# Cross-attention, attention and experts on one core: the order of the first loads and copies, and the way of the first four heads into their stacks

## The chip, the cores and the metric

The kernel runs on one core of one Trainium2 chip. The metric is device time in microseconds (us) of one execution; the median of several is compared. Less is better.

## The reference, cut to what matters

Four batches of 512 tokens of width 256 go through two stages. Stage A is attention of 16 heads of width 16 from the normalised tokens to a context of the same size; stage B is a small transformer layer: causal attention with rotated queries and keys (16 query heads, 4 key heads), then a mixture of 8 experts with 2 per token.

```python
x = x + tanh(g_xattn) * xattn(ctx, ctx, layernorm(x), mask)    # stage A
x = x + tanh(g_ffn) * ffn(layernorm(x))                        # stage B, then experts

def xattn(values, keys, query, mask):    # Wq, Wk, Wv are 16 x 16, shared by the heads
    energy = einsum("nqhd,nkhd->nhqk", query @ Wq.T, keys @ Wk.T)
    attn = softmax(where(mask == 0, -1e20, energy) / 16)
    return einsum("nhql,nlhd->nqhd", attn, values @ Wv.T) @ Wo.T + bo
```

## The kernel before, in words

**Units.** `attention_phase` (L100 to L1275) works through eight units: 0 to 3 are stage A of batches 0 to 3, 4 to 7 stage B. `expert_phase` comes after all of them. A unit has 16 steps, four to each group of four heads. In a step TensorE makes four score tiles of 128 queries by 512 keys, in two pairs of PSUM banks (L1220), and VectorE reads each pair once to get the row maxima (`TENSOR_REDUCE`, L1052). After four steps a group's maxima are split into two bf16 parts, transposed, gathered by ScalarE (L779, L785) and sent by SyncE with two small DMAs (L490, `max_rows`) into two rows of the query stack. Six steps behind its first score, TensorE makes the same scores transposed (`score_k`, L1236); they include the two rows, so they wait for that DMA. ScalarE takes the exponential (L771), and one step later TensorE multiplies with the values (L1256).

**Stacks.** The scores are made in bf16 from operands split into three bf16 parts. Per unit a query stack and a key stack hold six combinations of parts, 16 rows each: 96 rows, 16 heads, 512 tokens. Row 96 is the mask's bias, rows 97 and 98 the maxima; `constant_rows` (L219) sets rows 96 to 98 to ones in five stacks and to given values in one, with six DMAs of three partitions each. The parts are made with the head's dimension in the partitions (`key_parts`, `q_parts`: three parts, two halves c). To get 96 rows out of them, SyncE spills them to DRAM (`spill`, L377: three DMAs for the keys, six for the queries) and loads them back in the other layout (`stack`, L394). For unit 0 heads 0 to 3 are loaded first and the other twelve afterwards (`late_stacked`, waited for at step 4, L1204).

**Preparing a batch (`prep_a`).** Keys: mask (L880 or L531), product with the context (L884 or L535), then copy, subtract, copy, subtract to the three parts (L706, L894 for batch 0 on VectorE; L546, L550 for the others on GpSimd). Queries: moments of x on VectorE (L834, L838), reciprocal deviation on GpSimd (L540, L541), normalised rows on VectorE (L849), transposes on TensorE (L1134) copied out by ScalarE (L697), a projection with the folded weights (L1146), and again copy, subtract, copy, subtract (L717, L872, L723, and L903 for batch 0 or L563).

**Order of the work.** Each engine has its own instruction stream, and runs it in order. The streams come from one hand-written plan (L287 to L303): `run(c, beside(...))` gives, for each unit, the step at which a named piece starts; in each engine's own table (`schedule`) the piece has offsets in steps. `run(-1, ...)` is the lead-in before unit 0, without scores. A DMA belongs to the stream of the engine that issues it, and a wait ahead of it holds back all that follows in that stream. In the lead-in SyncE issues x, mask, context, `ident`, `bd_q`, `bd_k` of batch 0 and the values' context (L366 to L375, L439), then x of batch 1 once VectorE has normalised batch 0, then spills and stack loads. ScalarE issues the four constants of the second weight fold and the six `constant_rows` ahead of its first copy (L678 to L681), and in unit 0, once the first scores are there, all 18 constants for later stages (L683 to L687). The first fold (L1108) needs `bd_q` and `bd_k`. Batch 1's preparation (`prep_a` 1) is in the lead-in too: its transposes and projections stand ahead of unit 0 in TensorE's stream.

## Time and profile before

| | |
|---|---|
| median of 3 runs | 830.12 us (829.32 to 832.12) |
| the profiled execution | 831.13 us, span of its instructions 829.3 us |
| mean granted TensorE clock | 0.945 |
| busy: TensorE, VectorE, ScalarE, GpSimd | 84%, 61%, 50%, 33% of the span |
| DMA | 89.88 MB, mean 108 GB/s |

Engines in the rows below: PE is TensorE, PEld its weight loads, DVE VectorE, ACT ScalarE, POOL GpSimd; SPq, ACTq and POOLq are the DMA issues of SyncE, ScalarE and GpSimd. Times are from the start of the span. Brackets at the end of a row give the idle time ahead of it and what ended it. `w` is any tile that lies over the expert weights' memory (stacks, parts, the values); a row with xN stands for N instructions of a kind in a row.

### The profile page before, as it was taken

Reading aid. Unit: us, or ns where it says so; the run is one execution under the profiler, and the core shown is the slowest. Engines: PE = TensorE matmul, PEld = TensorE weight load, DVE = VectorE, ACT = ScalarE, POOL = GpSimd, SP = SyncE. Lnnn points to the kernel's source line nnn. Section 1 sums busy time; section 2 is a strip of 40 time slices with the busy share of each in tenths; the row PEclk is TensorE's granted clock in tenths of the full one; section 3 lists DMA queues with packets and bytes.
Section 4 is the critical chain, followed back from the end, with each engine's and each line's share of the span. In section 5 each row is a group of like instructions: output and inputs, shape, how many; then the busy total and the mean of one; then the engine's idle time right before and its main releaser. Section 6 shows DMA issues by size and latency. Waiting matters only on the chain. (4 is left out here: it accounts for less than half of the span.)

```text
span 829.3 us, 13793 instructions
## 1 busy us (share of the span) xinstructions
PE 696.0 (84%) x4664; PEld 415.3 (50%) x4665; DVE 506.5 (61%) x956; ACT 418.3 (50%) x836; POOL 271.1 (33%) x361
## 2 busy tenths in 40 slices
PE   0466999789989989999898988873399999999992
PEld 0211222223323323545553544523399999999992
DVE  2356798589899888689776775726533333333330
ACT  1223878466666667556555564530344444444430
POOL 3343254122322412314211201201345555555542
PEclk9999999999999999999999998956599999999996
DMA  8799346511921610625745523511023223332321
GB/s 147 220 299 284 115 147 189 169 52 44 242 67 32 182 55 9 191 71 164 207 154 170 157 75 106 178 53 51 22 39 51 45 46 51 51 45 46 50 38 19
DMA packets 48284, 89.88 MB, mean 108 GB/s; under 512 B 9207, under 2 KB 33787, under 8 KB 47071
## 3 DMA queue, kind: packets, MB, share of 16 engines
q1 hardware_dynamic: 34346, 63.66, 26.8%
q0 software_dynamic: 10944, 22.97, 13.0%
q10 hardware_dynamic: 2948, 2.66, 1.2%
q8 instruction: 26, 0.43, 0.2%
q14 instruction: 20, 0.16, 0.1%
HBM read 54.86 MB, written 34.15 MB: 107 GB/s over the span
## 5 line engine op out<-in xcount | busy, mean ns | idle before, releaser
L771 ACT ACTIVATE probs<-score_k 128x512 f32<-128x512 f32 (+3 forms) x512 | 246.0, 512 | 177.4 <-PE score_k L1240 90.6
L1052 DVE TENSOR_REDUCE neg_max<-score_q 128x2 f32<-128x1024 f32 (+3 forms) x256 | 256.4, 1016 | 80.1 <-PE score_q L1223 45.7
L1236 PE MATMUL score_k<-w 99*128 99x512 bf16 (+3 forms) x384 | 140.6, 366 | 22.0 <-DMA w<-max_rows 17.6
L1220 PE MATMUL score_q<-w 97*128 97x512 bf16 (+3 forms) x384 | 143.3, 380 | 9.6 <-DVE neg_max L1052 9.2
L1463 PE MATMUL up<-h_t,up_weights 128*128 128x128 f32 x1248 | 147.6, 277 | 0.0
L1463 PEld LDWEIGHTS up<-h_t,up_weights 128*128 128x128 f32 x1248 | 144.5, 194 | 0.1
L1220 PEld LDWEIGHTS score_q<-w 97*128 97x128 bf16 x384 | 37.9, 101 | 116.5 <-DVE neg_max L1052 62.4
L1591 DVE TENSOR_TENSOR g_t<-up,silu 128x512 f32<-128x512 f32 x39 | 27.0, 691 | 102.7 <-ACT silu L1500 102.7
L1494 ACT ACTIVATE up_weights<-w 128x2048 f32 x39 | 74.4, 1911 | 17.5 <-issue 10.0
L1500 ACT ACTIVATE silu<-up 128x512 f32<-128x512 f32 x39 | 23.3, 597 | 112.1 <-PE up L1463 112.1
L1407 POOL DMA_INDIRECT out<-y,rows_o x39 | 62.6, 1604 | 50.5 <-DVE y L1597 49.6
L1236 PEld LDWEIGHTS score_k<-w 99*128 99x128 bf16 x384 | 38.1, 99 | 74.5 <-ACT probs L771 27.2
L1472 PE MATMUL y_bank<-w,g_t 128*128 x312 | 73.7, 380 | 0.0
L1256 PE MATMUL pv<-probs,w 128*32 128x512 f32 x512 | 70.5, 624 | 0.0
L662 POOL TENSOR_TENSOR packed<-turned,rec 128x256 f32<-128x256 f32 x32 | 21.1, 661 | 133.2 <-DVE rec L1078 133.1
L1472 PEld LDWEIGHTS y_bank<-w,g_t 128*128 128x128 f32 x312 | 56.3, 191 | 6.2 <-issue 0.2
L1240 PE MATMUL score_k<-mask_kq,ident_bf 128*128 128x128 bf16 x256 | 58.5, 230 | 0.0
L1223 PE MATMUL score_q<-mask_qk,ident_bf 128*128 128x128 bf16 x256 | 57.3, 224 | 0.0
L1236 PE MATMUL score_k<-qb_stack,kb_stack 99*128 99x512 bf16 (+3 forms) x128 | 41.9, 333 | 12.3 <-DMA qb_stack<-max_rows 11.8
L1256 PE MATMUL pv<-probs,vb 128*32 128x128 f32 (+3 forms) x512 | 50.5, 469 | 0.4 <-ACT probs L771 0.4
L1398 POOL DMA_INDIRECT h<-normed_d,rows_i x39 | 39.5, 1013 | 31.2 <-POOL rows_i L1396 31.2
L1220 PE MATMUL score_q<-kb_stack,qb_stack 97*128 97x128 bf16 (+3 forms) x128 | 39.7, 310 | 2.4 <-DVE neg_max L1052 2.4
(197 smaller groups left out, 813.9 us busy)
## 6 DMA issues: line engine op xcount, KB each, us to landing
w<-in_w POOLq DMA_DIRECT2D x24, 512.0 KB, 5.1
w<-ka_d SPq DMA_DIRECT2D x3, 1536.0 KB, 9.5
w<-qa_d SPq DMA_DIRECT2D x3, 1536.0 KB, 10.7
x<-in_x SPq DMA_DIRECT2D x8, 512.0 KB, 7.0
ka_d<-w SPq DMA_DIRECT2D x4, 768.0 KB, 3.7
qa_d<-w SPq DMA_DIRECT2D x8, 384.0 KB, 5.4
qb_d<-w SPq DMA_DIRECT2D x8, 384.0 KB, 3.2
w<-qb_d SPq DMA_DIRECT2D x2, 1536.0 KB
```

What stands on the lines that cost most here:

```text
L771: nc.scalar.activation(probs[:, e % PT_QUADS, i, q0:S], score_k[n % SK_BUFS][:, q0:S], ACT.Exp, scale=SCALE[is_b(cc)]).then_inc(exp_done, 1)
L1052: nc.vector.tensor_reduce(neg_max[:, h // GH, (h - 1) % GH * NT + t:h % GH * NT + t + 1:NT], score_q[pair % SQ_PAIRS][:, :, 0:width], AX.X ...
L1220: ins = nc.tensor.matmul(bank[:, 0:width], stacks(c)[0][0:ROWS_MAX, h, t * P:(t + 1) * P], stacks(c)[1][0:ROWS_MAX, kv(c, h), 0:width], st ...
L1223: ins = nc.tensor.matmul(bank[:, width - P:width], ident_bf[:], mask_qk[:], start=False, stop=True)
L1236: ins = nc.tensor.matmul(score_k[n % SK_BUFS][:, q0:S], stacks(cc)[1][0:ROWS_EXP, kv(cc, h), kt * P:(kt + 1) * P], stacks(cc)[0][0:ROWS_EX ...
L1240: ins = nc.tensor.matmul(score_k[n % SK_BUFS][:, q0:q0 + P], ident_bf[:], mask_kq[:], start=False, stop=True)
L1256: ins = nc.tensor.matmul(pv[STRIP * h:STRIP * (h + 1), q0:S], (vb[(cc - B) % VB_BUFS] if is_b(cc) else va)[:, kt, kv(cc, g * GH + h), :], ...
L1398: nc.gpsimd.indirect_dma_start(h[i][:], None, normed_d[:], bass.IndirectOffsetOnAxis(rows_i[i][:], 0)).then_inc(gathered[i], 16)
L1407: nc.gpsimd.indirect_dma_start(a["out"], bass.IndirectOffsetOnAxis(rows_o[i][:], 0), y[i][:], None, compute_op=ALU.add).then_inc(added, 16)
L1463: ins = nc.tensor.matmul(bank[:, f, :], up_weights[:, 1 - i, c, w * FF + f * P:w * FF + (f + 1) * P], h_t[:, 1 - i, c, :], start=c == 0, s ...
L1472: ins = nc.tensor.matmul(y_bank[i][:], g_t[:, i, f, :], w2[:, down_expert, f, :], start=f == 0, stop=f == NF - 1)
L1494: nc.scalar.activation(up_weights[:, i, :, :], w13[:, bass.ds(e, 1), :, :].squeeze(1), ACT.Copy).then_inc(up_weights_done, 1)
```

## The change

It reorders the lead-in, splits pieces of the preparation of batch 1 into three, and gives unit 0's first four heads another way into their stacks.

- **First loads.** SyncE issues `ident`, `bd_q`, `bd_k` ahead of mask and context. ScalarE issues the six `constant_rows` after the mask has landed, and the four fold constants after the context has.
- **First four heads.** `stack_first` copies 16 partitions and two heads per DMA straight from the parts to the stack, six DMAs per stack and pair of heads. Heads 0 and 1 are issued by SyncE, heads 2 and 3 by GpSimd (keys) and ScalarE (queries). TensorE waits for the first pair at step 0 and for the second at step 2. The spills stay, for the other twelve heads; the query half c = 1 is spilled by ScalarE.
- **Bias row.** SyncE spills it early and loads it into row 96 right after the first key copies and a wait for the constant rows.
- **Batch 1.** Moments and normalised rows (`next_rows`) come right after batch 0's keys, VectorE's moments ahead of batch 0's query subtraction, GpSimd's part ahead of the values. The keys (`next_keys`) come at the end of the lead-in; the projections and query parts (`next_queries`) in steps 2 to 4 of unit 0.
- **Constants.** The 18 constants are issued by SyncE in four quarters at steps 6 to 9 of unit 0; the pieces `gates` and `empty_rows` that use them move from unit 0 to the first steps of unit 1. Batch 2's preparation in unit 0 starts at step 6, not 5.

```diff
     run(-1, beside((0, "fold_queries", 0), (0, "load_x", 0), (0, "load_context", 0), (0, "prep_a", 0),
-                   (3, "load_x", 1), (5, "load_context", 1), (5, "stack_a", 0), (0, "load_va", 0),
-                   (8, "spread_va", 0), (8, "prep_a", 1), (9, "fold_rest", 0)))
-    run(0, beside((2, "load_consts", 0), (13, "gates", 0), (0, "load_x", 2), (3, "load_context", 2),
-                  (5, "prep_a", 2), (4, "stack_a", 1), (9, "load_va", 1), (12, "load_x", 3),
-                  (14, "load_context", 3), (15, "empty_rows", 0)))
-    run(1, beside((0, "prep_a", 3), (9, "load_va", 2), (0, "spread_va", 1), (STACK_AT, "stack_a", 2), (10, "end_a", 0)))
+                   (1, "spill_bias", 0), (1, "load_x", 1), (1, "load_va", 0), (4, "first_keys", 0),
+                   (4, "next_rows", 1), (7, "fold_rest", 0), (8, "first_queries", 0), (8, "load_context", 1),
+                   (8, "first_spill", 0), (8, "spread_va", 0), (9, "stack_a", 0), (12, "next_keys", 1)))
+    run(0, beside((0, "load_x", 2), (2, "next_queries", 1), (3, "load_context", 2), (5, "stack_a", 1),
+                  (6, "prep_a", 2), (9, "load_va", 1), *((6 + n, "load_consts", n) for n in range(4)),
+                  (12, "load_x", 3), (14, "load_context", 3)))
...
+def stack_first(eng, stack_t, parts, runs, low, done):
+    for slot, part, count, step in runs:
+        for n in range(count):
+            eng.dma_start(stack_t[HD * (slot + n):HD * (slot + n + 1), NC * low:NC * (low + 1), :],
+                          parts[low::P // HD, part + n * step, :, :]).then_inc(done, 16)
+def spill(eng, slots, parts, runs, done):
+    for slot, part, count, step in runs:
+        of = (parts[:, part:part + count, :, :] if step else
+              parts[:, part:part + 1, :, :].to_broadcast([parts.shape[0], count, parts.shape[2], S]))
+        eng.dma_start(slots[slot:slot + count].rearrange("i p c t -> p i c t"), of).then_inc(done, 16)
...
     def load_context(b):
         wait(sp, bias_row_done, b)
         wait(sp, key_done, b)
-        sp.dma_start(mask_i, a["mask"][b].partition_broadcast(P)).then_inc(mask_in, 16)
-        sp.dma_start(ctx_t[:], a["ctx_t"][b]).then_inc(ctx_t_in, 16)
         if b == 0:
             for dst, name in first_consts:
                 sp.dma_start(dst, a[name]).then_inc(first_in, 16)
-    def spill(slots, parts, runs, done):
-        for slot, part, count, step in runs:
-            of = (parts[:, part:part + count, :, :] if step else
-                  parts[:, part:part + 1, :, :].to_broadcast([parts.shape[0], count, parts.shape[2], S]))
-            sp.dma_start(slots[slot:slot + count].rearrange("i p c t -> p i c t"), of).then_inc(done, 16)
+        sp.dma_start(mask_i, a["mask"][b].partition_broadcast(P)).then_inc(mask_in, 16)
+        sp.dma_start(ctx_t[:], a["ctx_t"][b]).then_inc(ctx_t_in, 16)
+    def spill_bias(b):
+        wait(sp, bias_row_done, b + 1)
+        sp.dma_start(bias_d[b].unsqueeze(0), mask_bias[:]).then_inc(bias_spilled, 16)
+    def stack_bias(b):
+        wait(sp, bias_spilled, (b + 1) * 16)
+        sp.dma_start(stacks(b)[1][MASK_ROW:MASK_ROW + 1, :, :],
+                     bias_d[b].unsqueeze(0).unsqueeze(0).to_broadcast([1, H, S])).then_inc(a_stacked, 16)
     def prep_a_keys(b):
         wait(sp, key_done, b + 1)
-        spill(ka_d[b], key_parts, K_PARTS, ka_spilled)
+        if b == 0:
+            stack_first(sp, stacks(0)[1], key_parts, K_PARTS, 0, first_keys_in[0])
+            wait(sp, rows_set, 16 * len(constant_rows))
+            stack_bias(0)
+        spill(sp, ka_d[b], key_parts, K_PARTS, ka_spilled)
     def prep_a_queries(b):
-        wait(sp, bias_row_done, b + 1)
-        sp.dma_start(bias_d[b].unsqueeze(0), mask_bias[:]).then_inc(bias_spilled, 16)
+        if b == 0:
+            wait(sp, qa2, NC)
+            stack_first(sp, stacks(0)[0], q_parts, Q_PARTS, 0, first_queries_in[0])
+            return
+        spill_bias(b)
         for c in range(NC):
             wait(sp, qa2, b * NC + c + 1)
-            spill(qa_d[b, :, :, c:c + 1, :], q_parts[:, :, c:c + 1, :], Q_PARTS, qa_spilled)
+            spill(sp, qa_d[b, :, :, c:c + 1, :], q_parts[:, :, c:c + 1, :], Q_PARTS, qa_spilled)
...
+    def first_spill(b):
+        spill(sp, qa_d[b, :, :, 0:1, :], q_parts[:, :, 0:1, :], Q_PARTS, qa_spilled)
+    def load_consts(quarter):
+        sp.wait_ge(score_ready, 1)
+        for dst, name in consts[quarter::4]:
+            sp.dma_start(dst, a[name]).then_inc(consts_in, 16)
...
-        stack(k_stack, ka_d[b], FIRST_HEADS if b == 0 else H, a_stacked)
+        if b == 0:
+            stack(k_stack, ka_d[b], H - FIRST_HEADS, late_stacked, FIRST_HEADS)
+        else:
+            stack(k_stack, ka_d[b], H, a_stacked)
...
-        q_stack, k_stack = stacks(b)
-        wait(sp, bias_spilled, (b + 1) * 16)
-        sp.dma_start(k_stack[MASK_ROW:MASK_ROW + 1, :, :],
-                     bias_d[b].unsqueeze(0).unsqueeze(0).to_broadcast([1, H, S])).then_inc(a_stacked, 16)
+        q_stack = stacks(b)[0]
         wait(sp, qa_spilled, (b + 1) * NC * COPIES)
         if b == 0:
-            stack(q_stack, qa_d[b], FIRST_HEADS, a_stacked)
-            stack(k_stack, ka_d[b], H - FIRST_HEADS, late_stacked, FIRST_HEADS)
             stack(q_stack, qa_d[b], H - FIRST_HEADS, late_stacked, FIRST_HEADS)
         else:
+            stack_bias(b)
             stack(q_stack, qa_d[b], H, a_stacked)
...
-        "load_x": {0: load_x}, "load_context": {0: load_context}, 
+        "load_x": {0: load_x}, "load_context": {0: load_context}, "spill_bias": {0: spill_bias},
+        "first_spill": {0: first_spill}, "load_consts": {0: load_consts},
+        "next_queries": {1: prep_a_keys, 2: prep_a_queries},
         "prep_a": {4: prep_a_keys, 7: prep_a_queries},
...
+    def prep_a_rstd(b):
+        pa_chain.begin(b)
+        wait(pool, pa_stats, b + 1)
+        pa_chain.link(nc.gpsimd.tensor_scalar(sc[:, 0, :], mv[:, :, 1], EPS, None, ALU.add))
+        nc.gpsimd.tensor_tensor(sc[:, 1, :], sc[:, 0, :], half[:], ALU.pow).then_inc(pa_rstd, 1)
...
-        if b > 0:
+        if b == 0:
+            prep_a_rstd(b)
+        else:
+            if b > 1:
+                prep_a_rstd(b)
...
+    def first_keys(b):
+        wait(pool, key_done, 1)
+        stack_first(pool, stacks(0)[1], key_parts, K_PARTS, 1, first_keys_in[1])
...
-        "gates": {0: gates}, "prep_a": {0: prep_a, 7: prep_a_thirds},
+        "gates": {0: gates}, "first_keys": {0: first_keys}, "prep_a": {0: prep_a, 7: prep_a_thirds},
+        "next_rows": {1: prep_a_rstd}, "next_keys": {0: prep_a}, "next_queries": {2: prep_a_thirds},
...
+    act.wait_ge(mask_in, 16)
+    for t, name in constant_rows:
+        act.dma_start(t[MASK_ROW:ROWS_EXP, :, :].bitcast(U16), a[name]).then_inc(rows_set, 16)
+    act.wait_ge(ctx_t_in, 16)
     for dst, name in fold_consts:
         act.dma_start(dst, a[name]).then_inc(fold_in, 16)
-    for t, name in constant_rows:
-        act.dma_start(t[MASK_ROW:ROWS_EXP, :, :].bitcast(U16), a[name]).then_inc(rows_set, 16)
-    def load_consts(b):
-        act.wait_ge(score_ready, 1)
-        for dst, name in consts:
-            act.dma_start(dst, a[name]).then_inc(consts_in, 16)
+    def first_queries(b):
+        wait(act, qa2, NC)
+        stack_first(act, stacks(0)[0], q_parts, Q_PARTS, 1, first_queries_in[1])
+    def first_spill(b):
+        spill(act, qa_d[b, :, :, 1:2, :], q_parts[:, :, 1:2, :], Q_PARTS, qa_spilled)
...
+                if b == 1:
+                    wait(act, first_keys_in[0], PARTS * 16)
+                    wait(act, first_keys_in[1], PARTS * 16)
...
+            if b == 1 and c == 0:
+                for low in range(2):
+                    wait(act, first_queries_in[low], PARTS * 16)
...
-        "gates": {0: gates}, "load_consts": {0: load_consts},
+        "gates": {0: gates}, "first_queries": {0: first_queries}, "first_spill": {0: first_spill},
+        "next_rows": {5: transposed(pa_t_ps, pa_t, norm_t, None, 0), 6: transposed(pa_t_ps, pa_t, norm_t, None, 1)},
+        "next_keys": {0: key_part(0), 1: key_part(1)},
+        "next_queries": {0: qa_part0(0), 1: lambda b: (qa_part0(1)(b), qa_part1(0)(b)), 2: qa_part1(1)},
...
-        "fold_queries": {2.75: fold_queries}, "fold_rest": {0: fold_rest}, "gates": {2: gates},
+        "fold_queries": {2.75: fold_queries}, "fold_rest": {2: fold_rest}, "gates": {2: gates},
+        "next_rows": {0: prep_a_stats(0), 0.25: prep_a_stats(1), 3.5: prep_a_norm(0), 3.75: prep_a_norm(1)},
+        "next_queries": {0: qa_rest(0), 1: qa_rest(1)},
...
+    def fold_ready(b):
         pe.wait_ge(fold_copied, 5)
...
+            if c == 0 and j == 2:
+                pe.wait_ge(first_keys_in[1], PARTS * 16)
+                pe.wait_ge(first_queries_in[1], PARTS * 16)
...
-                    wait(pe, a_stacked, (c + 1) * (STACKED + 16))
+                    if c == 0:
+                        wait(pe, first_keys_in[0], PARTS * 16)
+                        wait(pe, first_queries_in[0], PARTS * 16)
+                    wait(pe, a_stacked, c * STACKED + (c + 1) * 16)
...
-        "fold_queries": {0: fold_queries}, "fold_rest": {0: fold_rest}, "gates": {0: gates},
+        "fold_queries": {0: fold_queries}, "fold_rest": {0: fold_rest, 5: fold_ready}, "gates": {0: gates},
+        "next_rows": {4: transposes(norm, pa_norm, 1, pa_t_ps, pa_t, 0), 5: transposes(norm, pa_norm, 1, pa_t_ps, pa_t, 1)},
+        "next_queries": {0: qa_project(0), 1: qa_project(1)},
```

## Rows read from the trace of the kernel before

**Rows 1.** busy us by stretch and engine, granted clock, DMA share, GB/s

```profile
0.00:22.50 22.50, 0.00 (x0) 0.01 (x1) 5.96 (x17) 3.41 (x4) 6.94 (x16) 1.00 0.83 141
22.50:51.90 29.40, 15.30 (x34) 8.24 (x35) 10.63 (x23) 7.33 (x11) 14.37 (x12) 1.00 0.83 235
51.90:74.40 22.50, 13.67 (x28) 2.01 (x27) 15.10 (x15) 2.87 (x8) 6.00 (x5) 1.00 1.06 342
74.40:114.00 39.60, 37.36 (x182) 10.85 (x182) 33.36 (x49) 30.89 (x65) 13.21 (x12) 1.00 0.63 185
```

**Rows 2.** TensorE's waits in the first 75 us (total us, times, longest)

```profile
PE score_q L1108 <- DMA probs<-in_bd_k: 22.6, 1, 22.6
```

**Rows 3.** DMA issues of the first 5 us (count, KB, us to landing)

```profile
x<-in_x SPq DMA_DIRECT2D x1, 512.0 KB, 3.5
...
w<-in_mask SPq DMA_DIRECT2D x1, 256.0 KB, 6.3
...
probs<-in_bd_k SPq DMA_DIRECT2D x1, 64.0 KB, 19.5
```

**Rows 4.** busy time by stretch of 4 us, same columns as Rows 1

```profile
16.00:20.00 4.00, 0.00 (x0) 0.00 (x0) 0.00 (x0) 0.00 (x0) 0.00 (x0) 1.00 0.85 92
```

**Rows 5.** the DMA issue between 10 and 15 us, batch 1's x

```profile
x<-in_x SPq DMA_DIRECT2D x1, 512.0 KB, 11.3
```

**Rows 6.** timeline of the lead-in (start us, us, engine, line, operation, count)

```profile
1.66 0.53 ACTq L679 DMA_DIRECT2D probs<-in_bd_v  x1
...
2.87 0.99 ACTq L681 DMA_DIRECT2D w<-in_one_rows  x2
...
12.14 1.38 DVE L849 TENSOR_SCALAR norm<-x,mv,sc 128x256 f32<-128x256 f32 x4
...
14.69 1.06 ACT L706 ACTIVATE w<-key_res 128x1024 bf16<-128x1024 f32 x1 [1.37 <-DVE key_res L894]
...
24.24 0.60 ACT L697 ACTIVATE w<-side 128x512 f32<-128x512 f32 x1 [8.50 <-PE side L1134]
...
25.75 2.07 PE L1146 MATMUL side<-w,fold_qk 128*128 128x512 f32 x2 [0.69 <-ACT w L697]
...
30.19 0.69 DVE L872 TENSOR_TENSOR w<-score_q,w 128x512 f32<-128x512 f32 x1 [1.01 <-ACT w L717]
...
30.80 1.47 DVE L903 TENSOR_TENSOR w<-w 128x512 bf16<-128x512 f32 x2
...
31.51 4.22 SPq L381 DMA_DIRECT2D qa_d<-w  x6
32.19 1.40 DVE L834 BATCH_NORM_STATS2 stats<-x 128x6 f32<-128x256 f32 x4
33.62 0.38 DVE L838 BATCH_NORM_AGGREGATE mv<-stats 128x2 f32<-128x6 f32 x4
...
43.66 1.09 PE L1134 MATMUL side<-ident,norm 128*128 128x128 f32 x4 [10.42 <-issue]
```

**Rows 7.** timeline, unit 0 from first scores to first transposed score

```profile
52.71 1.91 PE L1220 MATMUL score_q<-w 97*128 97x512 bf16 x4
...
54.25 10.70 DVE L1052 TENSOR_REDUCE neg_max<-score_q 128x2 f32<-128x1024 f32 x9
...
65.56 0.45 ACTq L687 DMA_DIRECT2D tile_prefix<-in_tile_prefix  x1
66.06 0.22 ACT L779 ACTIVATE max_parts<-neg_max 128x16 bf16<-128x16 f32 x1 [11.06 <-PE score_q L1220]
...
67.74 1.17 SPq L490 DMA_DIRECT2D w<-max_rows  x2
...
74.38 0.61 PE L1236 MATMUL score_k<-w 99*128 99x512 bf16 x1 [4.74 <-DMA w<-max_rows]
```

**Rows 8.** DMA issues between 36 and 44 us, the late query stack

```profile
w<-qa_d SPq DMA_DIRECT2D x1, 1152.0 KB, 13.1
```

**Rows 9.** timeline of TensorE, inside unit 1

```profile
150.92 0.61 PE L1236 MATMUL score_k<-w 99*128 99x512 bf16 x1 [5.09 <-DMA w<-max_rows]
```

11 lines of the change are left out of this document (5 added, 6 removed).

## Prediction

> **What bounds the kernel now.** I read the busy time by stretch first, because the change touches only the lead-in and unit 0. TensorE does nothing in the first 22.5 us, then half a lead-in's work in 29.4 us, then 13.67 us in a stretch of 22.5; only from 74.4 us on is it dense, 37.36 us of 39.6 [rows 1]. So 74 us go by before the kernel runs at its pace, and what the lead-in gives up reaches the end of the run if nothing after it is tied to another clock than TensorE's stream; I see nothing that is.
>
> The waits of TensorE show the first limit: 22.6 us for `bd_k` [rows 2], a load of 64 KB issued near 3.1 that took 19.5 us [rows 3]. In that time the DMA engines were busy and slow, 92 GB/s at a share of 0.85 [rows 4] against 342 GB/s at 1.06 later [rows 1]. What was in flight and not later are the six loads of constant rows, issued from 2.87 us [rows 6], each into three partitions only; I take them for the cause. Everything that needs the fold then follows in order: the first copy of transposed queries at 24.24, the last query part at 32.27 (30.80 + 1.47), the spill's issues until 35.73 [rows 6], and the way through DRAM. The first scores start at 52.71, and VectorE reads nine pairs in 10.70 us, 1.19 each, so that stretch is VectorE's [rows 7]. Its end is a wait again: ScalarE issues constants until 66.01 and starts the group's maxima only then, the two rows are issued at 67.74 and TensorE gets them at 74.38 [rows 7]. I call the first score T0 (before: 52.71) and the first transposed score S6 (before: 74.38).
>
> **The change part by part.**
> Keys and first loads: with `bd_k` ahead of mask and context and nothing from ScalarE beside them, I let the mask land at 6.5 (7.5 before: 6.3 us after an issue near 1.2 [rows 3]). The context I let land 2.5 us earlier: the fold constants, 448 KB by their shapes, are 3.2 us at this stretch's 141 GB/s [rows 1], and I keep 0.7 for what else is beside it (0 to 3.2). ScalarE then issues four fold constants at 0.53 each, 2.1 us, ahead of its first key copy, and eats most of that. So I leave the second key copy where it was, ending at 15.75 [rows 6]; the last key part, which stood behind the fold on VectorE, is done near 17.
>
> Batch 1's x: VectorE ended batch 0's rows at 13.52 (12.14 + 1.38 [rows 6]), and takes that 2.5 us earlier; SyncE issues x at 11.1 and then the values' context. Its landing is the main unknown. Lower bound: 3.5 us, as batch 0's x at the start [rows 3], so 14.6. Upper bound: the slow stretch ended at 22.6 before; the constant rows are now issued at 6.6 instead of 2.87, so it may end 3.7 us later, at 26.3. Batch 1's x took 11.3 us before [rows 5], which would be 22.4. I take 20.5, the middle of the bounds.
>
> Queries: the moments of batch 1 now stand ahead of batch 0's query subtraction in VectorE's stream, a new wait for a DMA. Moments take 1.40 + 0.38, then four subtractions of 0.69 [rows 6]: 20.5 + 1.8 + 2.8 = 25.1 for the last query part. Without that wait the chain would need 8.0 us (24.24 to 32.27) from 15.75 on, 23.7; the other end is 26.3 + 4.6 = 30.9.
>
> From there to T0: the direct copies replace spill and reload on the path. SyncE issues six of them, 4.2 us at the spill's rate [rows 6]; none is in the trace, and the nearest row, two small DMAs in full traffic, landed up to 5.5 us after their issue [rows 7], which would be 34.8; the queues are nearly empty here, so I take 2 us (0 at the least) and they land at 31.3. ScalarE issues six copies and three spills, 9 x 0.53 = 4.8 us, ahead of batch 1's transposed copies; 0.60 for one of these and 1.09 for the second transposes [rows 6] come ahead of unit 0 in TensorE's stream. T0 = 25.1 + 4.8 + 0.6 + 1.1 = 31.6. GpSimd's six key copies and the second weight fold run beside this. The wait for the constant rows holds SyncE's bias row and key spill, and these have 5 us of room.
>
> On the queues I weigh a rule. The rows have six issues on one stream at 4.22 us [rows 6], so twelve query copies on SyncE alone would move T0 by up to 4.2; I count the third queue at that. The Trainium skill, DMA: Bandwidth & Descriptors, section Issuing engines are not separate DMA queues, says that such DMAs share the same 16 engines and that only the sequencer's time is saved, usually small beside the transfer. By it the sum is 810.5 with three queues, with no gain in the transfers themselves, and at most 814.7 with one.
>
> From T0 to S6: 21.7 before. The two projections of batch 1 now stand in steps 2 and 3: 2.07 each [rows 6]. TensorE makes a pair in 0.96 (1.91 for two [rows 7]). VectorE has two pairs in hand less that, 2 x 1.19 - 0.96 = 1.4; the next pair comes after 2.07 + 0.96 = 3.0, so VectorE idles 1.6 each, +3.2. Two query subtractions on VectorE, +1.4; two copies on ScalarE ahead of the gather, +1.2. ScalarE no longer issues constants: the eighth pair was read at 63.8, the maxima waited till 66.06, -2.2. The rows took 6.6 us from issue to use beside 1.9 MB of constants (by their shapes); now batch 1's key spill and batch 2's loads (1.5 MB) stand ahead of them, partly gone, so 3.5, -3.1. Together +0.5, with 3 us either way: S6 = 31.6 + 22.2 = 53.8, 20.6 us earlier.
>
> After S6: the 18 constants leave ScalarE's stream and come into SyncE's between the groups' rows; 18 issues at 0.45 to 0.53 [rows 6, 7] are 9 us of SyncE in a stretch of 40, and their bytes stand ahead of a group's rows once. I charge 1 us (0 to 5). `gates` and `empty_rows` move between two dense stretches at the same price. The twelve late heads are needed at step 4, some 14 us after T0 (eight pairs 9.5, the idle time 3.2, a subtraction, the first pair), 45.6. From 27 us on 4.2 MB by shapes (copies, batch 1's loads, spills, stacks) at 342 GB/s [rows 1] take 12.3 us, and the wait for the spill to land some 5, as the two rows took: 44.5, 1 us of room, no charge.
>
> **Sum.** 831.13 - 20.6 + 1.0 = 811.5 for the profiled execution; the median of the runs, 830.12, is 1.0 below it, so 810.5.
>
> **The rivals.**
> x late: the constant rows hold batch 1's x to 26.3. For it speaks that `bd_k` took 19.5 us while they landed, against it that x is issued 4.5 us after them and not with them. T0 is then 5.8 later: 816.3. The Trainium skill, DMA: Bandwidth & Descriptors, section Rules for kernel authors, says that an outermost dimension below 16 confines a DMA to that many engines; by that rule three engines carry all the rows and x has to wait for those three. The slow `bd_k` agrees; the rows show no engine by number.
>
> Late stacks: the other twelve heads keep the way through DRAM. Before, the query part took 13.1 us from its issue [rows 8]; issued near 38 it would land at 51 and hold step 4 by 5.5: 816.
>
> Constants ahead of the rows: inside unit 1 a group's rows already hold TensorE by 5.09 us [rows 9]; one or two such waits new in unit 0 would give 815 to 820.
>
> Slower: SyncE becomes the bound of unit 0. It then has in one stream six query spills, the key stack, two quarters of constants and only after these the second group's rows. At the 0.5 us an issue of now that is 9 us of 11; were an issue over 1.2 us, as for a full queue, each of the three remaining groups would wait some 8 us and unit 1 would wait for its query stack. That is 24 us given back, 834. Issues of 0.45 to 0.7 us in the trace speak against it.
>
> Nothing comes of it: unit 1 does not start earlier, since batch 1's stacks are late by as much as unit 0 is early. Batch 1's keys are only moved within the lead-in, so I think little of it: 830.
>
> **How the numbers follow.** Forecast 0.60 (own range 805 to 816: T0 and the stretch to S6 are open by 3 us each, which together I take as 5 to 6); x late 0.14; late stacks 0.10; constants ahead of rows 0.10; slower 0.03; nothing 0.03. The range 804 to 818 leaves out slower, nothing, the upper part of the third rival and the tails. A measurement can tell some 0.3%, 2.5 us: faster 0.94, same 0.03, slower 0.03.
>
> **What would show it.** In the changed profile TensorE should have no wait for `bd_k` near 22 us; the waits of VectorE should hold one for x of batch 1 ahead of the moments, ending near 20; T0 should be near 31.6 and S6 near 54; ScalarE's maxima should start right after the eighth pair; unit 0 from S6 on should take as long as before. I am wrong if x lands after 24, if step 4 waits for stacks, if a group's rows in unit 0 hold TensorE by over 2 us, or if the constant rows land without a slow stretch.

## The result and the profile after

The changed kernel takes 824.97 us (median of 18 runs, 820.07 to 830.17) where the kernel before takes 829.32 (median of 18 beside it, 825.42 to 834.28). The ratio is 0.9931, with a 95% interval from 0.9906 to 0.9956: faster by 0.7%, not a third of the 2.4% that were forecast (19.6 of 830.12 us), and above the upper end of the range. Executions of one kernel scatter by some 4 us to either side of the median, so I follow the work by marks in the profiled executions (spans 829.3 and 819.8 us), and use ratios for what a run is worth.

The stages first: busy time by stretch, same columns as [rows 1], cut at the changed kernel's own marks (moments of batch 1, first score, first transposed score, 39.6 us more).

```profile
0.00:23.20 23.20, 6.55 (x14) 3.26 (x15) 7.47 (x19) 5.57 (x8) 10.15 (x22) 1.00 0.72 162
23.20:35.25 12.05, 5.59 (x16) 3.91 (x17) 6.91 (x20) 1.82 (x3) 3.24 (x5) 1.00 0.60 188
35.25:60.15 24.90, 15.34 (x31) 3.50 (x31) 15.54 (x16) 5.96 (x12) 14.66 (x10) 0.78 0.98 300
60.15:99.75 39.60, 35.94 (x159) 10.17 (x159) 28.88 (x41) 27.54 (x56) 14.01 (x12) 0.84 0.92 256
```

The lead-in is short now: the first score's row stands at 35.46, with its weights from 35.25 on, in place of 52.71, and the first transposed score at 60.15 in place of 74.38 [rows 7]. But the last row is not as dense as its partner in [rows 1]. In 39.6 us TensorE makes 159 matmuls where it made 182, and the column of the granted clock reads 0.84 and not 1.00 (more on this column below), while the DMA engines are at a share of 0.92 and not 0.63. What was gained ahead of the first transposed score is partly given back there.

The timeline of the lead-in shows the steps one by one (start us, us, engine, line, operation; in brackets the idle time ahead and what ended it):

```profile
6.09 0.80 PE L1171 MATMUL score_q<-probs 128*128 128x128 f32 x2 [6.09 <-DMA probs<-in_bd_k]
...
14.69 1.06 ACT L761 ACTIVATE w<-key_res 128x1024 bf16<-128x1024 f32 x1 [1.29 <-DVE key_res L955]
...
15.78 1.23 DVE L955 TENSOR_TENSOR w<-key_res,w 128x1024 bf16<-128x1024 f32 x1 [0.92 <-ACT w L761]
...
23.20 1.41 DVE L895 BATCH_NORM_STATS2 stats<-x 128x6 f32<-128x256 f32 x4 [6.20 <-DMA x<-in_x]
...
26.29 1.50 DVE L964 TENSOR_TENSOR w<-w 128x512 bf16<-128x512 f32 x2
...
27.82 4.00 ACTq L353 DMA_DIRECT2D w<-w  x6
31.85 2.00 ACTq L360 DMA_DIRECT2D qa_d<-w  x3
...
35.46 1.91 PE L1291 MATMUL score_q<-w 97*128 97x512 bf16 x4
```

The wait for `bd_k` ends at 6.1 in place of 22.6 [rows 2]. VectorE's wait is for x of batch 1, as forecast, but it ends at 23.20. ScalarE's nine issues take 6.0 us. The DMA issues between 10 and 15 us (count, KB, us to landing) tell why x is late:

```profile
x<-in_x SPq DMA_DIRECT2D x1, 512.0 KB, 12.5
ctx_n<-in_ctx_n SPq DMA_DIRECT2D x1, 512.0 KB, 14.2
probs<-in_wo_a ACTq DMA_DIRECT2D x1, 256.0 KB, 13.0
```

The three largest loads issued behind the constant rows take 12 to 14 us, where batch 0's x, of the size of the first two, takes 3.5 [rows 3].

Unit 0 and the start of unit 1, from the timelines of TensorE, SyncE, GpSimd and ScalarE:

```profile
41.84 0.32 SPq L432 DMA_DIRECT2D w<-qa_d  x1
...
52.79 1.89 PE L1291 MATMUL score_q<-w 97*128 97x512 bf16 x4 [4.80 <-DMA w<-qa_d]
...
56.89 1.18 SPq L525 DMA_DIRECT2D w<-max_rows  x2
...
60.15 0.61 PE L1307 MATMUL score_k<-w 99*128 99x512 bf16 x1 [1.36 <-DMA w<-max_rows]
...
77.67 0.61 PE L1307 MATMUL score_k<-w 99*128 99x512 bf16 x1 [2.60 <-DMA w<-max_rows]
...
106.72 0.94 POOL L556 TENSOR_SCALAR bias_o<-bias_o,tanh_g 128x256 f32<-128x256 f32 x1 [7.09 <-ACT tanh_g L743]
107.74 1.95 POOL L575 TENSOR_SCALAR w<-w 128x512 f32<-128x512 int32 x1
109.77 2.49 POOL L579 TENSOR_TENSOR ctx_t<-ctx_t,w 128x512 f32<-128x512 f32 x2
...
112.35 1.06 ACT L761 ACTIVATE w<-ctx_t 128x1024 bf16<-128x1024 f32 x1 [3.00 <-POOL ctx_t L579]
...
113.95 0.61 PE L1307 MATMUL score_k<-w 99*128 99x512 bf16 x1 [3.16 <-ACT probs L829]
...
124.06 1.14 SPq L525 DMA_DIRECT2D w<-max_rows  x2
```

There are three new waits of TensorE: 4.80 us at step 4 (the fifth step, as the expectations call it) for the late heads' query stack, 2.60 for the second group's rows of maxima, and 3.16 at the start of unit 1. The last is a chain: GpSimd waits 7.09 us for the tanh of `gates`, which now stands ahead of batch 3's mask and context in its stream; ScalarE's copy of that context waits for GpSimd, and the exponentials behind the copy come late.

A mark for what is kept is the issue of unit 1's first rows of maxima: 124.06 here, and in the kernel before, by the same view of SyncE,

```profile
129.70 1.14 SPq L490 DMA_DIRECT2D w<-max_rows  x2
```

So the gain is 17.3 us at the first score, 14.2 at the first transposed score, 5.6 at unit 1. From one issue of rows of maxima to the next, the 8.6 us between the last two marks are lost like this: 0.7 up to the second group's issue (72.23), 3.5 up to the third's (91.81), 0.8 up to the fourth's (105.47) and 3.7 up to unit 1's. The second and the fourth of these stretches hold the waits of 2.60 and 3.16 us. From unit 1 on the plan is that of before. Up to 450 us the distance of the two profiled executions stays between 4.2 and 5.7 us; between 450 and 600 us it grows to 9.6, which is why their spans differ by 9.5 us and the medians by only 4.4. No run singles that step out, so I count 5.6.

A stall can cost more than its length. Windows in the first new wait and behind it, and around the second and the third:

```profile
48.00:52.00 4.00, 0.00 (x0) 0.00 (x0) 0.00 (x0) 1.20 (x3) 3.33 (x3) 0.64 0.93 200
...
60.00:64.00 4.00, 3.85 (x10) 1.22 (x10) 2.30 (x2) 2.39 (x4) 3.15 (x3) 0.50 1.04 339
...
74.00:78.00 4.00, 1.21 (x6) 0.62 (x7) 1.27 (x2) 0.51 (x2) 0.00 (x0) 0.80 0.81 186
78.00:82.00 4.00, 4.00 (x14) 0.79 (x13) 1.94 (x2) 1.68 (x3) 0.00 (x0) 0.50 0.97 225
...
112.00:116.00 4.00, 2.05 (x7) 0.44 (x11) 0.98 (x1) 3.18 (x5) 3.63 (x4) 0.74 0.00 0
```

Behind the wait of 2.60 us TensorE is fully busy for 4 us at a granted clock of 0.50, which is 1.2 GHz in place of 2.4, and makes 14 matmuls; at the full clock in e1 below it makes 23 in 4 us. The kinds differ between the two windows, but for score matmuls alone the profile gives 0.63 us each at 0.50 and 0.38 at 1.00. The wait of 4.80 us did the same: the clock reads 1.00 up to 49 us, falls to 0.50 during the wait and stays there until 66.

The column alone misleads in the kernel before. There it reads 1.00 from the start, yet behind the wait of 4.74 us [rows 7] the score matmuls last as long as those at 0.50, until 79 us, and only then 0.38:

```profile
77.77 0.63 PE L1236 MATMUL score_k<-w 99*128 99x512 bf16 x1
...
80.34 0.38 PE L1236 MATMUL score_k<-w 99*128 99x512 bf16 x1
```

By these durations both kernels are at the lower level when the first transposed score starts. What the change adds is the second slow stretch, from 77.67 to 83 us, and a short third one from 113.95 to 117.

### The profile page after: what moved, and what is told of

Its sections match the earlier page's. It is cut to its first block and busy times, and to the rows that moved or that the text cites. A ratio compares the mean times of both kernels' runs of the same rounds, so it can differ in the third digit from the quotient of the medians.

```text
span 819.8 us, 13824 instructions
## 1 busy us (share of the span) xinstructions
PE 693.4 (85%) x4664; PEld 415.2 (51%) x4665; DVE 505.0 (62%) x956; ACT 418.2 (51%) x836; POOL 273.6 (33%) x367
## 3 DMA queue, kind: packets, MB, share of 16 engines
q1 hardware_dynamic: 36154, 64.42, 27.0%
```

## The experiments

All marks in one table (us; each from its own profiled execution). Each ratio is to the kernel before, run on the same chip beside it, with its 95% interval.

| run | first score | wait at step 4 | first transposed score | unit 1's first rows | ratio |
|---|---|---|---|---|---|
| before | 52.71 | none | 74.38 | 129.70 | |
| the change | 35.46 | 4.80 | 60.15 | 124.06 | 0.9931 (0.9906 to 0.9956) |
| a1_gates | 36.65 | 4.57 | 61.23 | 121.76 | 0.9881 (0.9785 to 0.9976) |
| a2_rows_by_memset | 47.14 | none | 67.72 | 130.08 | 1.0015 (0.9970 to 1.0060) |
| a3_keys_early | 40.37 | none | 62.80 | 126.92 | 0.9959 (0.9915 to 1.0002) |
| a4_consts_scalar | 35.74 | 5.18 | 67.68 | 126.93 | 0.9952 (0.9901 to 1.0003) |
| b1_rows_by_gpsimd | 37.04 | 2.85 | 60.23 | 124.14 | 0.9916 (0.9880 to 0.9952) |
| b2_rows_keys_gates | 42.29 | none | 64.42 | 124.48 | 0.9912 (0.9877 to 0.9947) |
| b3_loads_alone | 47.19 | none | 71.43 | 127.00 | 0.9960 (0.9918 to 1.0001) |
| c1_rows_trimmed | 31.01 | 2.90 | 56.12 | 124.63 | 0.9906 (0.9873 to 0.9938) |
| c2_rows_gates | 31.65 | 2.00 | 56.50 | 120.74 | 0.9878 (0.9835 to 0.9920) |
| c3_context_behind | 31.28 | none | 61.99 | 127.16 | 0.9918 (0.9886 to 0.9949) |
| d1_rows_split | 31.20 | 2.92 | 55.98 | 120.51 | 0.9850 (0.9806 to 0.9894) |
| d2_rows_consts | 31.29 | 2.42 | 56.18 | 121.81 | 0.9891 (0.9848 to 0.9934) |
| e1_rows_at_start | 32.65 | 2.12 | 57.59 | 117.11 | 0.9816 (0.9789 to 0.9844) |
| e2_rows_consts_pe | 31.91 | 2.13 | 57.97 | 121.68 | 0.9840 (0.9819 to 0.9860) |

My theory for the lost gain had four parts: the constant rows make batch 1's x late; full queues make the late heads' stacks late; the constants on SyncE make the second group's rows late; and the moved `gates` stall unit 1. Each has a run.

**The gates.**

```diff
-  (12, "load_x", 3), (14, "load_context", 3)))
-run(1, beside((0, "gates", 0), (2, "empty_rows", 0), (0, "prep_a", 3), ...
+  (12, "load_x", 3), (13, "gates", 0), (14, "load_context", 3), (15, "empty_rows", 0)))
+run(1, beside((0, "prep_a", 3), ...
```

> Only the gates and the store of the empty rows go back to steps 13 and 15 of unit 0; all else is the changed kernel. Theory (the move put GpSimd's wait for the tanh ahead of the mask and the context of batch 3, and so TensorE waits 3.16 us for the probabilities at 113.95, and a stretch at half the clock follows): that wait falls under 0.5 us, the first rows of maxima of unit 1, issued at 124.06 in the changed kernel, go out 3.5 to 5 us sooner against the second rows of maxima of unit 0, and the time is 3 to 5 us under the changed kernel's. Rival (the context of batch 3 arrives as late anyhow, or another wait takes its place): the wait stays over 2 us and the rows move by less than 1 us.

TensorE's wait at that place is down from 3.16 us to 0.62:

```profile
112.57 0.39 PE L1307 MATMUL score_k<-w 99*128 99x512 bf16 x1 [0.62 <-ACT probs L829]
```

This execution is 1.16 us behind the changed kernel's at the fourth group of unit 0 (106.63 against 105.47) and 2.30 ahead at unit 1's first rows: 3.5 us come from this place alone. The interval of the ratio is wide (four runs), but the place is shown.

**The constant rows.** First without loading them at the start. Only the part for unit 0 is shown; GpSimd writes unit 1's, and the last pair's are loaded in unit 2:

```diff
-for t, name in constant_rows:
-    act.dma_start(t[MASK_ROW:ROWS_EXP, :, :].bitcast(U16), a[name]).then_inc(rows_set, 16)
+for t in (q_stacks[0], k_stacks[0]):                    # VectorE, first in its stream
+    nc.vector.memset(t[MASK_ROW:ROWS_EXP, :, :], 1.0).then_inc(rows_set, 1)
```

> The rows of constants of the first four stacks are written by VectorE (the two of unit 0, at the start) and GpSimd (the two of unit 1, behind the mask row), and those of the last pair are loaded by SyncE in unit 2: no such row is loaded at the start. Theory (the six loads of rows, one partition to a packet, hold up the other loads): the wait of VectorE for x of batch 1, which ends at 23.20, ends by 18, and the first score, at 35.25, comes 3 us or more sooner; in the end 3 to 5 us less. Rival (the loads of context, output weights and context rows alone fill the queues): x still lands at 22 to 24 and the first score moves by less than 1 us.

The run is no faster than the kernel before, since a memset of 3 x 8192 values takes VectorE 6.88 us (I had let it fit into idle time) and both stand ahead of its first work. The cause shows in part, in the DMA issues between 9 and 30 us of that run:

```profile
x<-in_x SPq DMA_DIRECT2D x1, 512.0 KB, 3.7
ctx_n<-in_ctx_n SPq DMA_DIRECT2D x1, 512.0 KB, 4.5
probs<-in_wo_a ACTq DMA_DIRECT2D x1, 256.0 KB, 3.6
```

The three loads that took 12.5, 14.2 and 13.0 us land in 3.7, 4.5 and 3.6 without the rows. But x is issued only at 24.13 here, in place of 10.66, so this run alone does not tell the rows from the time of issue. A second try gave the memsets to GpSimd, two values at a time (`.bitcast(F32)`):

> As the run with the rows of constants written in place of loaded, but all four by GpSimd and two values at a time (the memset of 8192 values took 6.88 us there, so about 3.4 us each): unit 0's rows after the mask row, unit 1's behind the second batch's reciprocal deviations. Theory (the loads of rows hold up x of batch 1): x, issued at 10.7, lands in 3.5 to 6 us, VectorE does not wait for it, the last query part ends at 22 to 24 (27.8 in the changed kernel) and the first score comes at 29.5 to 31.5 (35.25). In the end up to 4 us less; the late heads' stacks come sooner by as much, so the wait of 4.80 us at the fifth step stays within 2 us of its size. Rival (the rows only shifted the queues, and GpSimd's memsets delay the first key copies as much): the first score at 34 or later.

x was issued only at 17.31 and landed in 3.9 us; VectorE waited 0.51 for it. The first score came at 37.04, so the theory's number falls and the rival's holds, for another reason than it gives. GpSimd and VectorE in the timeline of that run:

```profile
9.53 7.28 POOL L614 MEMSET w<- 3x4096 f32 x2
...
9.36 7.92 DVE L925 TENSOR_SCALAR norm<-x,mv,sc 128x256 f32<-128x256 f32 x4
```

VectorE's four instructions, 1.38 us in [rows 6] and in the changed kernel too, last until GpSimd's memsets are over: the two exclude each other. The next pair of memsets does it again: from 26.15 GpSimd is at it for 7.11 us, and the next four of these instructions, begun by VectorE at 26.98, take 7.29. The Trainium skill, SBUF — State Buffer, section Who interferes with whom, says of such instructions that VectorE in its two-port mode and GpSimd share one pair of ports, and that the later one blocks for the whole instruction. The trace agrees in who waits and for how long; it shows no ports.

The third try writes nothing and loads less. Of a query stack only row 96 must be set, since rows 97 and 98 are written with the maxima; of a key stack only rows 97 and 98.

```diff
+q_row, k_rows = (MASK_ROW, MASK_ROW + 1, "one_rows"), (ROWS_MAX, ROWS_EXP, "one_rows")
+first_rows = [(q_stacks[0], *q_row), (k_stacks[0], *k_rows)]           # ScalarE, behind the mask
+other_rows = [(q_stacks[1], *q_row), (k_stacks[1], *k_rows),           # SyncE, step 11 of unit 0
+              (q_stacks[3], *q_row), (k_stacks[3], MASK_ROW, ROWS_EXP, "kb_rows")]
```

> The rows of constants are still loaded, but only those that nothing overwrites later (row 96 of a query stack, rows 97 and 98 of a key stack: 9 rows in place of 18, of those of the last pair three short ones kept), and at the start only the three of unit 0; the rest at step 11 of unit 0 on SyncE; TensorE waits for them ahead of units 0 and 1. No engine writes rows, so VectorE and GpSimd do not exclude each other. Theory: x of batch 1 lands by 15 to 17 (23.2 in the changed kernel), VectorE no longer waits for it, the last query part ends at 21 to 24 (27.8) and the first score comes at 28.5 to 31.5 (35.25). The late heads' stacks move up with it, so the wait at the fifth step stays at 3 to 6 us; the time 3 to 6 us under the changed kernel's if the move is kept to the end. Rival (the copies from 24 to 52 are bound by their bytes and begin with the keys' spill, which does not move): the first score comes sooner, but the wait at the fifth step grows by as much and the first transposed score stays within 1.5 us of 60.15.

Timeline of VectorE, TensorE and SyncE in that run:

```profile
16.03 1.40 DVE L897 BATCH_NORM_STATS2 stats<-x 128x6 f32<-128x256 f32 x4
...
20.94 1.48 DVE L966 TENSOR_TENSOR w<-w 128x512 bf16<-128x512 f32 x2
...
31.01 1.91 PE L1296 MATMUL score_q<-w 97*128 97x512 bf16 x4
...
56.12 0.61 PE L1312 MATMUL score_k<-w 99*128 99x512 bf16 x1 [1.30 <-DMA w<-max_rows]
...
82.21 0.56 SPq L225 DMA_DIRECT2D w<-in_one_rows  x2
...
93.08 0.61 PE L1312 MATMUL score_k<-w 99*128 99x512 bf16 x1 [4.07 <-DMA w<-max_rows]
```

Here x is issued at 10.72, as in the changed kernel (10.66), beside the same loads and three rows in place of eighteen, and it lands in 4.4 us and not 12.5 (DMA issues between 10 and 15 us):

```profile
x<-in_x SPq DMA_DIRECT2D x1, 512.0 KB, 4.4
```

This is what shows the rows as the cause. The theory's numbers hold down to the first transposed score: VectorE waited for x no longer, the query part ended at 22.4, the first score came 4.45 us sooner and the first transposed score 4.03. Then it is lost: the other rows, issued at 82.21 ahead of the third group's rows of maxima, hold these, and TensorE waits 4.07. At unit 1 the run is level with the changed kernel. It was my own edit that put the price of the rows at another place. With the gates back as well:

> The last kernel with the gates back at step 13 of unit 0. Theory (two stalls at two places, so their gains add): no wait of 3 us at the start of unit 1, and 2 to 4 us under the run with the trimmed rows alone; 5 to 10 us under the changed kernel, 1.3 to 1.9% under the kernel before. Rival (they are not additive, since the reload of the other rows at step 11 or the gates' wait for the constants stalls unit 0): within 2 us of the run with the gates alone.

Unit 1's first rows went out 3.89 us sooner than in c1, so the gain from the gates shows here too; the ratio improves by less than its interval. The gain of the trimmed rows did not come on top: against the run with the gates alone the mark is 1.0 us sooner and the ratio the same (0.9878 and 0.9881), as the rival has it. The reason is its own: the wait of 3.96 us for the third group's rows stayed. Two runs moved the other rows away from it, first to step 13:

```diff
-(11, "other_rows", 0), (12, "load_x", 3), (13, "gates", 0), ...
+(12, "load_x", 3), (13, "other_rows", 0), (13, "gates", 0), ...  # unit 1's; the last pair's at step 13 of unit 2
```

> The run with trimmed rows and the gates back, in which the reload of the other rows at step 11 stood right ahead of the third group's rows of maxima and TensorE waited 3.96 us for these: now unit 1's three rows are loaded at step 13 of unit 0, behind those rows of maxima, and the last pair's at step 13 of unit 2. Theory: that wait falls under 1 us, the fourth group's rows of maxima of unit 0, at 105.85 there, go out by 102.5, and the first of unit 1 at 116 to 118 (120.74 there, 124.06 in the changed kernel); the time 6 to 9 us under the changed kernel's, ratio to the kernel before 0.982 to 0.986. Rival (the queues are full at step 12 anyway, with batch 2's keys and its queries' spill): a wait of over 2.5 us stays and the first rows of unit 1 stay after 119.5.

The wait for the third group's rows went, and a new one stands in TensorE's timeline of that run at unit 1's first score, which needs row 96:

```profile
99.53 0.61 PE L1298 MATMUL score_q<-w 97*128 97x512 bf16 x1 [3.57 <-DMA w<-in_one_rows]
```

So the queues were not full "anyway": the rows were behind the one wait and behind the other. But by their numbers the rival's marks came (a wait of over 2.5 us, and 120.51), and the theory's 116 to 118 was missed. The ratio, 0.9850, lies in the theory's range. Then unit 1's three rows went to the start as well, behind the fold's operands on ScalarE:

> The last kernel but one (trimmed rows, gates back) with unit 1's three rows loaded by ScalarE at the start, behind the fold's operands, so that no row is loaded in unit 0. Theory (what the first loads gain is kept once nothing is put in the way later): x of batch 1 is at most 1 us later than with three rows (VectorE's moments at 16.0 there), the first score by 32, no wait for rows at 99.5 (3.57 us there), the fourth group's rows of maxima of unit 0 by 102.5, the first of unit 1 by 117.5 (124.06 in the changed kernel); ratio to the kernel before 0.979 to 0.985. Rival (the gain of the loads is eaten in unit 0 whatever is done, because the copies of batch 1 and the constants fill the queues there): the first rows of unit 1 after 119.5.

All of the theory's marks were met but the first score (32.65, forecast by 32) and the moments (17.67, 1.64 later than in c1, forecast at most 1). VectorE did not wait for x there, which landed in 5.9 us; the mask came 0.87 us later in this execution, and the two issues for unit 1's rows, 0.75 us, stand ahead of ScalarE's first copy. TensorE's timeline in that run:

```profile
32.65 1.91 PE L1299 MATMUL score_q<-w 97*128 97x512 bf16 x4
...
57.59 0.61 PE L1315 MATMUL score_k<-w 99*128 99x512 bf16 x1 [1.80 <-DMA w<-max_rows]
...
74.31 0.39 PE L1315 MATMUL score_k<-w 99*128 99x512 bf16 x1 [1.86 <-DMA w<-max_rows]
```

The stretch behind the first transposed score, by the columns of [rows 1] and to be read beside the last row of the stages above, and 4 us of it:

```profile
57.60:97.20 39.60, 33.97 (x164) 9.88 (x164) 29.98 (x43) 28.19 (x59) 14.78 (x13) 0.94 0.93 262
...
79.00:83.00 4.00, 4.00 (x23) 1.31 (x27) 1.85 (x3) 2.84 (x6) 3.84 (x3) 1.00 0.96 213
```

The wait of 1.86 us at 74.31 does not take the clock down, and the matmul behind it lasts 0.39, not 0.61. That was not in the plan, and I count it as luck. In d1 a wait as long, at the same place, did take it down, to 0.50 until 79 us:

```profile
72.69 0.61 PE L1314 MATMUL score_k<-w 99*128 99x512 bf16 x1 [1.84 <-DMA w<-max_rows]
```

So of the 3.4 us by which e1's mark at unit 1 is ahead of d1's, some 2.0 came between the second and the third group's rows (16.88 against 18.93) with the clock, and 3.5 between the third and the fourth's (15.18 against 18.68) with the rows' wait; against them stand a start 1.6 us later and 0.5 us behind the fourth group's. At 818.08 us (median) and a ratio of 0.9816 this version beats the kernel before by 1.8%, and its interval lies wholly under that of the change.

**The late stacks.** The late heads' keys were copied right behind their spill:

```diff
-(9, "stack_a", 0), (12, "next_keys", 1)))
+(5, "stack_a", 0), (12, "next_keys", 1)))       # the late queries' copy stays at step 12
```

> The late heads' keys are copied from scratch right behind their own spill (step 5 before unit 0) and not at step 9, ahead of the query copies; the late heads' queries stay where they are. Theory (the queries' stack lands at 52.8 because the keys' 1.15 MB stand in the queues ahead of it): TensorE's wait of 4.80 us ahead of the fifth step falls under 1 us, the first transposed score, at 60.15, comes 4 to 5 us sooner. Against it stands up to 2 us on the first score, if the copy holds up x of batch 1 or the first copies. Rival (the spills of the queries themselves are late, or the mask and context of batch 1 fill the queues): the wait stays over 3 us.

The wait of 4.80 us went, and as much came back ahead of it and behind it, in TensorE's timeline of that run:

```profile
40.37 1.86 PE L1294 MATMUL score_q<-w 97*128 97x512 bf16 x4 [4.04 <-DMA w<-w]
...
62.80 0.61 PE L1310 MATMUL score_k<-w 99*128 99x512 bf16 x1 [4.49 <-DMA w<-max_rows]
```

SyncE waited for the keys' spill to land until 30.32, so the first query copies left at 30.69 in place of 27.82, behind 1.15 MB in the queues. Together with the memsets and the gates it was the same (there the wait at the first step is 4.55; this expectation wrongly puts the wait of 4.04 at the third step):

> The last kernel with, besides, the late heads' keys copied behind their spill and the gates back at step 13 of unit 0. Theory (the early copy of keys cost as much as it gave only because it met the loads of rows and the first copies in full queues; without the rows they are free at 17 to 28): the wait at the third step (4.04 us there) is under 1 us, the wait at the fifth under 1.5 us, the first transposed score at 50 to 53 (60.15 in the changed kernel), no wait of 3 us at the start of unit 1, and the time 6 to 12 us under the changed kernel's, so 1.4 to 2.2% under the kernel before. Rival (the stretch from 30 to 60 is bound by the bytes of all its copies, whatever their order): the first transposed score at 56 or later and less than 5 us gained.

The rival's number holds: 64.42. Its reason is not shown by this run, as GpSimd's memsets delay VectorE here as in b1 and the first score comes only at 42.29. Nor did it help to take the mask and context of batch 1 out of the way (`load_context` behind `first_spill` and `stack_a`):

> The last kernel with the mask and context of batch 1 loaded behind the spill of the queries and the copy of the late heads' keys, in place of ahead of them. Theory (the queues are full from 32 to 52, and what stands ahead of the late queries' stack decides when it lands): 0.75 MB less ahead of it, at the 200 to 400 GB/s of that stretch 2 to 4 us, so the wait at the fifth step shrinks by 2 to 4 us and the first transposed score comes as much sooner. Rival (the context then comes late to GpSimd, and batch 1's chain, or the rows of maxima behind it, takes the time back): the second group's rows of maxima of unit 0 no earlier than in the last kernel.

The wait at step 4 went; but GpSimd had the mask of batch 1 only at 40.97, all of that batch's chain came late, and TensorE waited 10.39 us for its query subtraction at 51.38. The second group's rows went out at 74.03, 5.2 us after those of c2. The third row of the stages has the DMA engines at a share of 0.98, and in these three runs what was pulled ahead there pushed something else back. That only fewer bytes, or an earlier start of all, shorten it is my conclusion; c1 has the earlier start, and no run took bytes out.

**The constants.**

```diff
-*((6 + n, "load_consts", n) for n in range(4))     # SyncE
+(2, "load_consts", 0)                              # ScalarE, all 18
```

> The 18 constants go back to ScalarE, all at step 2 of unit 0, as in the kernel before. Theory (their bytes and SyncE's issues make the second group's rows of maxima late): TensorE's wait of 2.60 us at 77.67 goes, but the constants then compete with the late heads' stacks, whose wait of 4.80 us grows by 2 to 4 us: no gain in sum, the time within 2 us of the changed kernel's. Rival (the copy of batch 1's keys, 1.5 MB ahead of the rows in the queues, makes them late): the wait at the second group stays at 2 us or more.

The wait for the second group's rows is gone. The price was not where the theory had it, as the wait at step 4 grew by 0.4 us and not by 2 to 4: the maxima stand behind ScalarE's issues, as in [rows 7]. `max_parts` starts at 59.82 after 12.87 us, and the first transposed score comes at 67.68. Most of that is regained by the third group: unit 1's first rows are 2.87 us later than in the change, and the ratio is within its interval of the change's. So the move of the constants to SyncE gave 2.87 us at this mark. Two steps later on SyncE, in the kernel of d1:

> The last kernel with the four quarters of the constants two steps later (8 to 11), each behind the rows of maxima of its step. Theory (the first two quarters, issued at 59 to 64, fill the queues under the second group's rows of maxima, for which TensorE waits 1.56 us in the run with trimmed rows and gates): that wait falls under 0.7 us and the second group's rows come 1 to 2 us sooner against the last kernel; the end up to 2 us sooner. Rival (batch 1's keys, 1.5 MB, do it): the wait stays over 1.3 us; and the tanh, which needs all constants, then waits at step 13 and holds ScalarE, up to 3 us slower.

The wait for the second group's rows went here too (0.73 us are left, for ScalarE), so the constants cause it and not batch 1's keys. But TensorE waits for all constants in `gates`, 6.28 us at 91.95. With that wait moved to the end of step 15, in the kernel of e1:

> The same with the constants two steps later (8 to 11), and TensorE's wait for them, which cost 6.28 us at step 13 when they came two steps later, at the end of step 15. Theory (the first two quarters of constants, not batch 1's keys, hold up the second group's rows of maxima): TensorE's wait for these rows (1.84 us with the constants at 6 to 9) stays under 0.7 us as in the other run with late constants, no wait for constants over 1 us comes in its place, and the first rows of unit 1 go out 1.5 to 4 us sooner than in the kernel run beside it. Rival (each stall moves to the next transfer that is late): a wait of 2 us or more for other rows or copies appears in unit 0 and the gain is under 1 us.

TensorE's timeline of that run:

```profile
94.50 0.61 PE L1315 MATMUL score_k<-w 99*128 99x512 bf16 x1 [6.67 <-DMA w<-max_rows]
```

Again the second group waits for nothing and the third waits instead, 6.67 us; unit 1's first rows are 4.57 us later than in e1. The rival holds: in all places tried the constants were paid for by one group's rows or another's, and by the mark at unit 1 steps 6 to 9 on SyncE were the cheapest. By the ratio e1 and e2 are not told apart.

**The first loads alone**, in the kernel before (order of SyncE's and ScalarE's first loads, nothing else):

> The kernel before with only the order of the first loads changed (the two small matrices ahead of mask and context, the rows of constants behind the mask, the fold's operands behind the context); no direct copies, nothing else moved. Theory (this part alone takes 22.6 to 6 us off the wait for the small matrix, and the order of before behind the first transposed score costs nothing): the first score at 45 to 48 (52.71 in the kernel before), all of it kept to the end of unit 0, and the time 4 to 7 us under the kernel before, as much as the whole change gave. Rival (x or context of batch 1 becomes the wait in its place, or it is given back in unit 0): the first score after 50, under 2 us in the end.

The first score came at 47.19 as the theory has it, 5.5 us sooner. It was not kept: ScalarE's constants again hold the maxima, which start at 58.32 right behind the last of these issues, and the two rows then take 10.9 us from issue to use, in place of 6.6 [rows 7]. TensorE waits for them almost twice as long:

```profile
71.43 0.61 PE L1238 MATMUL score_k<-w 99*128 99x512 bf16 x1 [8.96 <-DMA w<-max_rows]
```

At unit 1's first rows this part alone gains 2.7 us, where the whole change gains 5.6.

## Why the prediction was wrong, by its steps

The direction was right (a chance of 0.94 for faster), and so were the end of the wait for `bd_k`, the end of the second key copy (15.75) and of the last key part (near 17 forecast, 17.01), and the new wait of VectorE for x. That the constant rows made `bd_k` slow is borne out by what they did to x; no run took them away from `bd_k` alone. Two of the prediction's own signs of being wrong came: step 4 waits for stacks, and a group's rows hold TensorE by 2.60 us. The sum failed at four places. They make up the 14.0 us by which the mark at unit 1 missed: 3.9 at the first score, 2.5 from there to the first transposed score, 7.6 behind it, the clock in part among these.

**Batch 1's x and ScalarE's issues.** x landed 2.7 us later than the 20.5 taken between the bounds 14.6 and 26.3; nine issues at 0.53 = 4.8 took 6.0. Together they are the 3.9 us by which the first score missed 31.6. The rows as cause are shown by c1, where x takes 4.4 us with three rows in place of eighteen and is issued at the same time; a2 and b1 agree (3.7 and 3.9 without them). The Trainium skill, DMA: Bandwidth & Descriptors, section Rules for kernel authors, says that an outermost dimension under 16 confines a DMA to that many engines; the 4.4 us against 12.5 go with this, but which engines they were, no row here shows. ScalarE's nine issues stand ahead of the transposed copies in c1 and e1 too, and take 6.9 us there; no run moved them.

**The late stacks at "no charge".** The sum of bytes gave one us of room, 44.5 against 45.6. The query stack landed near 52.7, and TensorE waited 4.80 us for it. One us of room for a load that took 13.1 us in the row of before [rows 8] was too little to leave the charge at nothing. From the first score to the first transposed one 22.2 were forecast and 24.7 came. That is not simply the 4.80: in a3, without that wait but with 4.49 for the rows of maxima, the stretch took 22.4, and in c3, where 10.39 for a query subtraction came in its place, 30.7.

**"After S6 I charge 1 us".** This was the largest miss: 55.3 us from the first transposed score to unit 1's first rows became 63.9, 8.6 more. `gates` "between two dense stretches at the same price" was the plain error. The step counted what the instructions cost and not what stands behind them in GpSimd's stream: its wait for the tanh held batch 3's mask and context, then ScalarE, then TensorE. Putting it back gave 3.5 of the 8.6. Another 3.5 lie between the second and the third group's rows, where the constants' wait of 2.60 stands and the slow matmuls behind it; how the 3.5 divide between them is not singled out. The other 1.4 are spread over two stretches without a new wait, and their cause stays open.

**The clock.** The prediction let a stall cost its own length. In the changed kernel the clock fell to 0.50 in each of the three new waits or right behind it. The 0.84 behind the first transposed score, where [rows 1] has 1.00, overstates the loss, as the kernel before starts that stretch with slow matmuls too. And the length of a wait does not tell whether the clock falls: it fell behind 1.56 us in c2 and 1.84 in d1, and not behind 1.86 in e1.

As rivals I had x late, late stacks, and constants ahead of the rows, and gave each its own chance, as if only one of them could happen. They happened together, each in part. The rows account for x, the constants for the second group's rows (d2); that the late stacks have the full queues as their cause, with the bytes of the old lead-in pressed into a shorter time, I take from the DMA share of 0.98 and no run shows it by itself. SyncE as the bound did not come: its issues of constants stayed at 0.4 to 0.6 us.

## What to carry to other kernels

When a change pulls a start forward, follow it to the first point where everything is again as it was, and let the risks on the way add up: waits that share a resource, here the DMA queues, can come together. Price a moved piece by what is queued behind its wait on each engine, not by its instructions. Before moving a slow load about, ask what of it is needed at all: the best version here loads half of the rows, six of them at the start and the rest in unit 2; loading three at the start and the others in the midst of unit 0 gave the time back there.

## What the runs showed of the hardware

- Loads into a few partitions slow down what is loaded beside them, not only themselves: 512 KB took 12.5 us beside 18 such rows, 5.9 beside six (e1), 4.4 beside three (c1), 3.7 and 3.9 beside none (a2, b1).
- A memset's time goes by the values in one partition: on GpSimd 2048 fp32 values in 128 partitions took 1.80 us and 4096 in three about 3.6. 8192 bf16 values in three took 6.9 us on GpSimd and 6.88 on VectorE, so writing the same bytes as fp32 took about half.
- GpSimd's memset held up VectorE's normalisation, 7.92 us in place of 1.38.
- Behind its wait of 2.60 us TensorE ran busy at a granted clock of 0.50; behind one of 1.86 us in e1 it stayed at 1.00, and behind 1.84 in d1 and 1.56 in c2 it fell. In a3 it fell only some 1.5 us after a wait of 3.47 us had ended.
